# Row-maximum search with half-height products, two at a time, and a written-out projection stage

### What is the reference?

```python
# x: (8, 512, 64, 64); latent width L = 64; concepts: (256, 64)
def conv1x1(x, w):
    return jnp.einsum('bchw,oc->bohw', x, w / np.sqrt(w.shape[1]))
def attention(q, k, v):
    score = jax.nn.softmax(jnp.einsum('bcn,bcm->bnm', q, k), axis=-1)
    return jnp.einsum('bnm,bcm->bnc', score, v)

th, ph, g = (conv1x1(x, w).reshape(B, L, HW) for w in (w_theta, w_phi, w_g))   # HW = 4096
lat = attention(th, ph, g).reshape(B, L, H, W)
sa_out = gamma_sa * conv1x1(lat, w_o) + x
enc = conv1x1(sa_out, w_theta).reshape(B, L, HW)
lat2 = attention(enc, concepts.T, concepts.T).reshape(B, L, H, W)
out = gamma_moca * conv1x1(lat2, w_o) + sa_out
```

### What was edited?

Search products contract over 64 rows in place of 128: the search queries hold the high part of the queries in both halves (two transfers of 64 partitions in place of one of 128), and the low part is left out of the search. Searches are issued in pairs, the first on array rows 0 to 63 and the second on rows 64 to 127, each to a bank of its own. In attention a pair waits until every earlier search has been reduced; before, a search waited for the one two before it. By the new order in searched(i), the two searches of a pair there take the same 128 queries and two neighbouring blocks of keys. In projection two pairs stand where four single searches stood. The loop over projection iterations is written out.

```diff
@@ -136,11 +136,12 @@
         raw_ct = resid[:, 3, 0:CONCEPTS]
 
         score_bank = [bank(f"score_bank{i}") for i in range(2)]
-        max_bank = [bank(f"max_bank{i}") for i in range(2)]
-        sum_bank = bank("sum_bank")
-        total_bank = bank("total_bank")
+        max_pair = bank("max_pair", (PART, 2, 512))
+        sum_pair = bank("sum_pair", (PART, 2, 512))
+        max_bank = [max_pair[:, i, :] for i in range(2)]
+        sum_bank, total_bank = sum_pair[:, 0, :], sum_pair[:, 1, :]
         side_bank = [bank(f"side_bank{i}") for i in range(2)]
-        first_search_bank = max_bank + [sum_bank, total_bank]
+        first_search_pair = [max_pair, sum_pair]
 
 
         consts_in, weights_in = sem("consts_in"), sem("weights_in")
@@ -218,11 +219,7 @@
 
         def schedule(loop, project, attend, finish, tail):
             def batch(b, side):
-                project(b, 0, 0)
-                with loop(0, (BLOCKS - 4) // 2) as pair:
-                    project(b, 2 * pair + 1, 1)
-                    project(b, 2 * pair + 2, 0)
-                for j in range(BLOCKS - 3, BLOCKS):
+                for j in range(BLOCKS):
                     project(b, j, j % 2)
                 attend(b, 0, 0, side, first=True)
                 with loop(0, (BLOCKS - 2) // 2) as pair:
@@ -250,6 +247,10 @@
                 had2 = (0 if i else (BATCH - 2) * BLOCKS) + (0 if concept else PAIRS) + pair
                 yield lane, j, (BATCH - 1) * BLOCKS + j, n2, had1, had2
 
+        def searched(i):
+
+            return i // 2 % SUBS, i // (2 * SUBS) * 2 + i % 2
+
         def splits_ahead(b, j):
 
             return not (is_last(b) and isinstance(j, int) and j >= BLOCKS - XSLOTS)
@@ -270,8 +271,9 @@
                 sp.dma_start(x_in[:, slot, :, :], src).then_inc(x_loaded[slot], 16)
 
             def load_search_q(b, j, parity):
-                sp.dma_start(raw(search_q[:, parity, :]), raw(queries_flat[:, q_cols(b, j)]))\
-                  .then_inc(search_q_loaded[parity], 16)
+                for half in (0, 64):
+                    sp.dma_start(raw(search_q[half:half + 64, parity, :]), raw(queries_flat[0:64, q_cols(b, j)]))\
+                      .then_inc(search_q_loaded[parity], 16)
 
             sp.dma_start(ident[:, :], consts).then_inc(consts_in, 16)
 
@@ -687,7 +689,7 @@
             def take_max(entry, out, searched):
 
                 dve.wait_ge(max_ready, entry + 1)
-                nc.vector.reduce_max(out, searched[:, :], AX.X).then_inc(max_taken, 1)
+                nc.vector.reduce_max(out, searched, AX.X).then_inc(max_taken, 1)
 
             def finish_max(kb):
                 dve.wait_ge(max_taken, (kb + 1) * SEARCHES + SEARCH_BANKS)
@@ -697,7 +699,8 @@
 
                 for s in range(SUBS):
                     at = slice(j, j + 1) if isinstance(j, int) else ds(j, 1)
-                    take_max(b * BLOCKS * SEARCHES + j * SUBS + s, tile_max[:, s, at], first_search_bank[s])
+                    take_max(b * BLOCKS * SEARCHES + j * SUBS + s, tile_max[:, s, at],
+                             first_search_pair[s // 2][:, s % 2, :])
 
             def low_values(b, j):
                 kb = b * BLOCKS + j
@@ -792,8 +795,8 @@
                     add_probs(b, j, t)
                     if not last:
                         for i in range(done, SEARCHED[t]):
-                            take_max((n + 1) * SEARCHES + i, tile_max[:, i % SUBS, i // SUBS:i // SUBS + 1],
-                                     max_bank[i % 2])
+                            s, block = searched(i)
+                            take_max((n + 1) * SEARCHES + i, tile_max[:, s, block:block + 1], max_bank[i % 2])
                         if done < SEARCHES == SEARCHED[t]:
                             finish_max(n + 1)
                         done = SEARCHED[t]
@@ -838,21 +841,24 @@
             last.then_inc(setup_pe, 1)
             pe.wait_ge(setup_ready, 1)
 
-            def first_search(b, j, s):
-
-                entry = b * BLOCKS * SEARCHES + j * SUBS + s
+            def first_search(b, j, h):
+                entry = b * BLOCKS * SEARCHES + j * SUBS + 2 * h
                 pe.wait_ge(high_ready, b * BLOCKS + j + 1)
-                pe.wait_ge(max_taken, entry + 1)
-                mm(first_search_bank[s][:, :], search_q[:, 0, s * PART:(s + 1) * PART], keys_high[:, block_cols(j)],
-                   start=True, stop=True).then_inc(max_ready, 1)
+                pe.wait_ge(max_taken, entry + 2)
+                for i, rows in enumerate((slice(0, 64), slice(64, 128))):
+                    s = 2 * h + i
+                    mm(first_search_pair[h][:, i, :], search_q[rows, 0, s * PART:(s + 1) * PART],
+                       keys_high[rows, block_cols(j)], start=True, stop=True).then_inc(max_ready, 1)
 
             def search(kb, parity, i):
-
+                if i % 2 == 1:
+                    return
                 entry = kb * SEARCHES + i
-                pe.wait_ge(max_taken, entry - 1 + SEARCH_BANKS)
-                mm(max_bank[i % 2][:, :], search_q[:, parity, (i % SUBS) * PART:(i % SUBS + 1) * PART],
-                   keys_high[:, (i // SUBS) * BLOCK:(i // SUBS + 1) * BLOCK], start=True, stop=True)\
-                    .then_inc(max_ready, 1)
+                pe.wait_ge(max_taken, entry + SEARCH_BANKS)
+                for h, rows in enumerate((slice(0, 64), slice(64, 128))):
+                    s, block = searched(i + h)
+                    mm(max_bank[h], search_q[rows, parity, s * PART:(s + 1) * PART],
+                       keys_high[rows, block_cols(block)], start=True, stop=True).then_inc(max_ready, 1)
 
             def shift_row(kb):
 
@@ -896,22 +902,19 @@
                     if not isinstance(b, int) or b > 1:
                         pe.wait_ge(clat_ready, (b - 1) * BLOCKS + FIRST)
                 else:
-                    pe.wait_ge(search_q_loaded[0], 16 * (b * (BLOCKS // 2) + 1))
+                    pe.wait_ge(search_q_loaded[0], 32 * (b * (BLOCKS // 2) + 1))
                     first_search(b, j - 1, 0)
                 if not (isinstance(kb, int) and kb == 0):
                     pe.wait_ge(g_copied, kb)
                 product(g, w_g_split, high, start=True)
                 if not first:
-                    first_search(b, j - 1, 1)
                     turn_g(b, j - 1)
                 pe.wait_ge(x_low_pool, kb + 1)
                 pe.wait_ge(x_low_dve, kb + 1)
                 product(tp, w_tp_high, x_low, stop=True).then_inc(thetaphi_ready, 1)
-                if not first:
-                    first_search(b, j - 1, 2)
                 product(g, w_g_split, x_low, stop=True).then_inc(g_ready, 1)
                 if not first:
-                    first_search(b, j - 1, 3)
+                    first_search(b, j - 1, 1)
 
             def score(b, j, t):
 
@@ -992,8 +995,8 @@
                 kb = b * BLOCKS + j
                 if first:
 
-                    for s in range(SUBS):
-                        first_search(b, BLOCKS - 1, s)
+                    for h in range(2):
+                        first_search(b, BLOCKS - 1, h)
                     turn_g(b, BLOCKS - 1)
                     shift_row(kb)
 
@@ -1010,7 +1013,7 @@
 
                     if not last:
                         if t == 0:
-                            pe.wait_ge(search_q_loaded[1 - parity], 16 * (b * (BLOCKS // 2) + (j + 1) // 2 + 1))
+                            pe.wait_ge(search_q_loaded[1 - parity], 32 * (b * (BLOCKS // 2) + (j + 1) // 2 + 1))
                         if done < SEARCHED[t]:
                             search(kb + 1, 1 - parity, done)
                         if t == SHIFT_STEP:
```

### Where does the old version spend its time?

One profiled execution on the slowest core, in us unless ns is written; L12 is line 12 of the kernel. 1 busy time (PEld: TensorE's weight loads), 2 busy tenths in 40 slices (PEclk: granted clock), 3 DMA queues, 4 the chain that ended last, 5 costly groups with the idle time before them and its releaser, 6 DMA issues.

```text
span 3888.7 us, 66118 instructions
## 1 busy us (share of the span) xinstructions
PE 3558.3 (92%) x15304; PEld 2625.1 (68%) x15304; DVE 3134.9 (81%) x5103; ACT 2822.7 (73%) x5185; POOL 3014.0 (78%) x2308
## 2 busy tenths in 40 slices
PE   6999999998999989998899989999899999999974
PEld 5777667666777667776677766777667776677642
DVE  6999588886988769886798858998588896888843
ACT  4888678786877858777687767877677776777841
POOL 2999678884988939888598876988668895788942
PEclk9999999999999989999999999999999999999986
DMA  4000110003222142222322223222232223122278
GB/s 127 5 12 5 60 52 17 17 8 114 59 61 71 58 127 71 67 70 60 104 71 70 71 69 99 71 70 68 77 107 71 61 59 120 47 69 71 65 214 264
DMA packets 210700, 289.80 MB, mean 75 GB/s; under 512 B 78512, under 2 KB 79024, under 8 KB 210352
## 3 DMA queue, kind: packets, MB, share of 16 engines
q1 hardware_dynamic: 210352, 286.31, 24.5%
HBM read 185.60 MB, written 83.89 MB: 69 GB/s over the span
## 4 chain that ended last, share of the span: by engine, by line
PE 45%; DVE 21%; issue 18%; POOL 7%; ACT 4%; DMA 2%; DVEq 1%; ACTq 0%; POOLq 0%; SPq 0%
DVE total_bank L742 10%; PE score_bank L918 6%; POOL probs_low L440 6%; DVE tile_max L690 6%; PE sum_bank L1036 6%; PE score_bank L920 5%; PE sum_bank L1030 5%; PE max_bank L853 5%; PE score_bank L883 5%; PE side_bank L883 3%; PE side_bank L971 2%; DVE total_bank L736 2%; ACT probs_high L553 2%; ACT probs L550 2%; PE side_bank L871 1%
## 5 line engine op out<-in xcount | busy, mean ns | idle before, releaser
L440 POOL TENSOR_TENSOR probs_low<-probs,probs_high 128x512 fp32r<-128x512 f32 x2048 | 2618.5, 1307 | 335.1 <-PE sum_bank L1036 164.5
L550 ACT ACTIVATE probs<-score_bank 128x512 f32<-128x512 f32 x2048 | 1233.8, 602 | 549.4 <-PE score_bank L920 364.3
L690 DVE TENSOR_REDUCE tile_max<-max_bank 128x1 f32<-128x512 f32 (+1 forms) x1920 | 1286.2, 681 | 254.4 <-PE max_bank L853 219.9
L742 DVE TENSOR_TENSOR total_bank<-total_bank,probs 128x512 f32<-128x512 f32 x1856 | 1280.1, 690 | 93.5 <-ACT probs L550 71.2
L553 ACT ACTIVATE probs_high<-score_bank 128x512 fp32r<-128x512 f32 x2048 | 1230.1, 601 | 0.0
L918 PE MATMUL score_bank<-queries,keys_high 128*128 (+1 forms) x2048 | 848.0, 414 | 51.7 <-ACT probs_high L553 39.4
L1036 PE MATMUL sum_bank<-probs_low,values 128*128 128x512 f32 x2048 | 842.8, 412 | 38.7 <-POOL probs_low L440 29.8
L853 PE MATMUL max_bank<-keys_high,search_q 128*128 128x512 f32 x1792 | 796.8, 445 | 47.8 <-DVE tile_max L690 44.5
L1030 PE MATMUL sum_bank<-probs_high,values 128*128 128x512 f32 x2048 | 816.6, 399 | 4.1 <-ACT sums_t L534 2.2
L920 PE MATMUL score_bank<-queries_shift,keys_low 128*128 (+1 forms) x2048 | 816.5, 399 | 0.0
L1036 PEld LDWEIGHTS sum_bank<-probs_low,values 128*128 128x128 f32 x2048 | 385.9, 188 | 234.3 <-POOL probs_low L440 158.8
(11 more groups left out here) (162 smaller groups left out, 3472.8 us busy)
## 6 DMA issues: line engine op xcount, KB each, us to landing
x_in<-in_x SPq DMA_DIRECT2D x64, 1024.0 KB, 5.5
resid<-in_x SPq DMA_DIRECT2D x56, 1024.0 KB, 5.6
out<-resid SPq DMA_DIRECT2D x56, 1024.0 KB, 4.2
search_q<-queries SPq DMA_DIRECT2D x64, 256.0 KB, 3.2
lat_in<-lat_scratch SPq DMA_DIRECT2D x120, 128.0 KB, 3.1
mix_in<-lat_scratch SPq DMA_DIRECT2D x112, 128.0 KB, 3.2
mix_in<-clat_scratch SPq DMA_DIRECT2D x112, 128.0 KB, 3.3
lat_scratch<-lat_out SPq DMA_DIRECT2D x64, 128.0 KB, 2.0
```

What stands on the lines that cost most here:

```text
L440: nc.gpsimd.tensor_tensor(probs_low[:, t % NL, :], probs[:, t % NE, :], raw(probs_high[:, t % NE, :]), ALU.subtract).then_inc(probs_low_re ...
L550: nc.scalar.activation(probs[:, t % NE, :], score_bank[t % 2][:, :], ACT.Exp).then_inc(probs_ready, 1)
L690: nc.vector.reduce_max(out, searched[:, :], AX.X).then_inc(max_taken, 1)
L742: nc.vector.tensor_tensor(total[:, :] if t == KEYTILES - 1 else total_bank[:, :], total_bank[:, :], probs[:, t % NE, :], ALU.add).then_inc ...
```

### What were the times without the change?

| what | before |
|---|---|
| time, median of 3 runs | 3889.38 us |
| profiled execution's own span | 3888.7 us |
| TensorE matmul busy | 3558.3 us (92%), 15304 instructions |
| VectorE busy | 3134.9 us (81%) |
| ScalarE busy | 2822.7 us (73%) |
| GpSimd busy | 3014.0 us (78%) |
| search products in attention (line 853) | 1792, mean 445 ns |
| maximum reductions (line 690) | 1920, mean 681 ns |
| additions to the totals (line 742) | 1856, mean 690 ns |
| chain that ended last, by engine | PE 45%, DVE 21%, issue 18%, POOL 7%, ACT 4% |

### Did it help?

The kernel now needs 3.8% more time.

The changed kernel takes 4030.89 us (median of four runs, 4030.43 to 4031.87) against 3887.54 us before (3883.33 to 3890.55): a ratio of 1.0375, 95% interval 1.0363 to 1.0387. It is slower by about 143 us, where 3838 us was forecast. The mean clock granted to TensorE over the span is 0.959 of full speed, and 0.963 before.

What follows compares the result with a forecast made beforehand. TensorE was taken to bound projection, VectorE and TensorE in alternation attention. 3889 less 22 in projection and 45 in attention gave 3822 us; as the attention part might be half as large, 3838 us was said, between 3785 and 3905.

Steps and rivals of the forecast that it cites:

- The reading that TensorE sets the pace in projection: Projection: TensorE is the bound, products start 0.23 us apart, iterations lie 6.70 us apart, with no gap between.
- the saving: Each pair of searches sharing the array: 0.23 us at best in place of 0.46, counted as 0.15 to 0.2 us saved.
- The projection term: Projection iterations: two search pairs in each of 64, 0.17 us saved per pair, 22 us in all.
- The attention term: Attention blocks: 1.5 us saved less 0.7 us lost in each, net 0.8 x 56 = 45 us saved.
- The wait: Attention: both banks must be drained before a pair starts, mainly felt at steps 4 and 17; 0.7 us a block lost.
- The strongest way to the other side: Attention: halves do not overlap, TensorE and VectorE take turns, 0.9 us added to each of 56 blocks, 3940 us; slower had 0.18.
- Written-out projection: Projection loop: no gap seen at its jump, so unrolling it was given no gain.
- The doubled query transfer: Query load in two transfers: it moves the same bytes, so no effect was given.

### Why the kernel became slower where 3838 us was forecast

The main cause is that the paired searches cost TensorE time in place of saving it, and that TensorE in addition waits for both banks ahead of each pair. In attention the two are of one size: with the pairs and their wait, but every product over 128 rows, the kernel took 88 us more than before; with half-height products in the same pairs it took 171 us more. A plain attention block (not the first of its stage, and without the loop's jump) went from 48.6 us to 49.6 and to 50.7, and 2.1 x 56 blocks are 118 of the 143 us that the whole change cost.

The reading that TensorE sets the pace in projection, with no gap between its products, was right in the main: starts lay 0.23 us apart, and the iteration grew from 6.70 to 7.01 us as TensorE's work grew. But there was a gap: in the kernel before, TensorE stood still for about 0.25 us in each looped iteration, ahead of the product on x_low, which started when VectorE had x_low ready, 1.06 us behind the turns. With the loop written out that distance was 0.81 us and the iteration mostly 6.47 us.

The step that failed first was the saving: "a pair takes 0.23 us in place of 0.46, 0.15 to 0.2 us saved". In the trace after, the two products do run side by side, but they hold TensorE for 0.43 us, and the products on either side come 0.09 to 0.10 us later each. In the trace weights are loaded ahead only between products of one row size, 229 ns ahead in the median; at each change of row size, on the way in and on the way back, the load starts 2 ns ahead of its product. A run with half-height searches one at a time, with the old wait, puts a price on it: a visit from the 128-row size to the 64-row size and back costs 0.39 us over a plain product whether it holds one search or two. Its 32 visits a block made a plain block 9.0 us longer and the kernel 608 us slower; part of that is the granted clock, which fell to 0.50 for 27 us at a time behind the loop's jump (mean 0.938, before 0.963). A pair saves one product of 0.23 us against that 0.39, so it loses 0.16 us. Sixteen pairs lose 2.6 us of TensorE a block, of which 1.1 reached the block's length. The Trainium skill, page "TensorEngine Tiling (Array Packing)", section Key Properties, says that changing the tiling mode drains TensorE, and these 0.39 us agree with that. The Trainium skill, page "TensorE: Matmul & The Clock Gate", section Measured speedup vs the span model, counts about 4 ns for each further product that is packed beside the first, and the trace agrees: the two of a pair start 3 ns apart in the median.

The projection term, 22 us saved, therefore had the wrong sign. An iteration lost 0.40 us at the changes of row size and won 0.09 by the two pairs, 6.70 to 7.01 us. Beside the kernel with only the loop written out, pairs in projection made the kernel 57 us slower and a steady iteration 0.54 us longer: the same 0.31, and 0.23 more since TensorE waited for x_low on VectorE again, which a moved search and the written-out loop had covered. The granted clock, 0.962 for 0.971, can be up to 37 us of the difference.

The attention term was to be 1.5 us a block saved on TensorE less 0.7 lost to the wait. The wait existed and was undersized: 1.0 us a block, and more around the jumps and stage ends, 88 us in all and not 0.7 x 56 = 39. It was sought in two steps where a pair stands right behind a reduction, but the traces show it spread over many: the waits of TensorE's weight loads for a reduction went from 293 to 537 in number and from 142 to 294 us, and ScalarE's for scores from 364 to 591 us, since the scores stand behind the search in TensorE's queue. The half-height products then cost a further 1.1 us a block in place of saving 1.5.

The strongest way to the other side was named with its time, 0.9 us a block and 3940 us, for halves that do not overlap and TensorE and VectorE taking turns. Full-height pairs with the wait are that case, and measured 1.0 us a block and 3969.89 us. That the halves would not overlap was wrong, they do. What was missing beside it was the cost of changing the row size.

Written-out projection was given nothing, and brought 42 us alone. The loop's jump was judged by a few of TensorE's rows in projection. What went unseen is some 14 us in the projection stages and, above all, ScalarE's idle of 3.6 us behind the jump of the attention loop, during which the profile shows three transfers of instructions, and the granted clock of 0.50 that followed TensorE's own idle there. With the loop written out the mean clock rose from 0.963 to 0.971. The changed kernel does not keep all of it: its intervals with that jump are again mostly 3.4 us longer than a plain block, and it is VectorE's reduction that is late there (10 idles, 25.5 us), with an instruction transfer 2.0 to 2.3 us before the reduction starts in each. Which instructions come late behind a jump differed from program to program, and the runs do not say why.

The doubled query transfer was given nothing, and that was near enough: each half landed in 2.9 us where the whole took 3.2, and TensorE's eight waits for a stage's first queries went from 29.7 to 30.4 us. It was not tested alone.

The parts do not add up exactly. Alone they are -42 for the loop, +57 for the projection pairs and +171 for the attention pairs, 186 us together, and the whole change measured 143. The difference of about 40 us was not settled; the plain blocks and steady iterations are alike in both, so it lies around the loops' jumps and the stage ends. The granted clock can hold half of it: by (1 - clock) x span, an estimate and the most it can have been, the parts lose 39 us to a lower clock and the whole change 21.

### What carries over to other kernels?

Before splitting the array between two small products, look at what stands on either side: in a stream of 128-row products a lone visit to 64-row size cost 0.39 us, more than the 0.23 us product that sharing saved, and only with four products in one visit did TensorE come out ahead (0.86 us for 0.93). Grouping them has a price of its own in the engine that drains them: ask whose order the group upsets. And where two buffers alternate between engines, a wait for both turns the overlap into taking turns, and whatever stands behind it in the same queue is late as well. Compare the granted clock of two runs before their times are taken apart: a short idle of TensorE was followed by half speed for 3 us in one kernel and for 27 us in another.

### What was not expected of the hardware?

- Changing the row size of TensorE's products, at a granted clock of 1.00: 0.09 us late on the way in, 0.43 us for one product or for two side by side, 0.10 us late behind. Two pairs in a row took 0.33 us each, above the 0.23 us of a plain product.
- Weight loads started 229 ns ahead of their products between products of one row size, and 2 ns ahead at every change of it.
- Writing out one loop moved the time of another that was not edited: the interval with the attention loop's jump fell from 52.6 to 49.6 us, as ScalarE's 3.6 us idle behind it went away, and 42 us (1.1%) of the kernel with it. Transfers of instructions stood in each of the idles, three of 8 KB.
